# Two-layer transformer block on one core: attention batches in turns, later loads, value buffers with fixed columns

## The edit

The batches of attention layers 0 and 1 are computed in the layer order 0 0 1 0 1 0 1 1 where they were 0 0 0 0 1 1 1 1. The loads of x from the third chunk on, of most weights and of the first experts are issued after the loads of the second quad of the first batch. In the first two chunks the split into bf16 terms moves from GpSimd to ScalarE (first term, directly from PSUM) and VectorE. In layer 2 a value buffer is used again only by quads with the same column, and is cleared and given its ones only at its first use there. VectorE's `normalise` uses another instruction, the one of the expert output's input `YN` moves to ScalarE, and waits that an earlier one covers are dropped.

```diff
+STAGES = [(0, 0), (0, 1), (1, 0), (0, 2), (1, 1), (0, 3), (1, 2), (1, 3)]
+LATE = len(STAGES)
+STAGES += [(2, b) for b in range(BATCHES)]
...
-        for a, L in enumerate(LAYERS):
...
-            for b in range(BATCHES):
+        for n, (a, b) in enumerate(STAGES):
...
+        for n, (a, b, j) in enumerate(self.values):
+            k = (b * QUADS + j) // 2
+            v = n % VSLOTS if a < 2 else 2 * (k % 3) if j % 2 == 0 else 1 + 2 * (k % 2)
+            former = [q for q in range(n) if self.value_slot[q] == v]
...
+def lead_in(a, c):
+    return a == 0 and c < 2
...
 (SyncE)
-            for c in range(1, CHUNKS):
-                sp.dma_start(X[:, tiles(c), :], x_v[:, tiles(c), :]).then_inc(x_in[c], 16)
-                if c == 1:
-                    weights([n for n in w if n not in FIRST], w_in)
-            for name, t in experts0.items():
-                sp.dma_start(t, t_in[name]).then_inc(e_in[0], 16)
+            sp.dma_start(X[:, tiles(1), :], x_v[:, tiles(1), :]).then_inc(x_in[1], 16)
...
+                if kind == "LD" and step[1:] == (0, 0, 0, 1):
+                    for c in range(2, CHUNKS):
+                        sp.dma_start(X[:, tiles(c), :], x_v[:, tiles(c), :]).then_inc(x_in[c], 16)
...
 (GpSimd, pad_values)
-                step_done(pool.memset(VG[:, v, :, :, :], 0.0))
...
-                pool.memset(VG[:, v, :, :, col + L.hd:col + L.hd + 1], 1.0)
+                if a < 2 or TB.values[former][0] < 2:
+                    step_done(pool.memset(VG[:, v, :, :, :], 0.0))
+                    pool.memset(VG[:, v, :, :, col + L.hd:col + L.hd + 1], 1.0)
...
 (GpSimd, split_parts)
+                if part == 0 and lead_in(a, c):
...
+                    pool.tensor_tensor(sq, f, f, ALU.mult).then_inc(squared, 1)
+                    return
...
 (ScalarE, expo)
-                if TB.units_before(e):
+                if TB.units_before(e) > (TB.units_before(e - 1) if e else 0):
                     act.wait_ge(summed, TB.units_before(e))
...
 (ScalarE, P2)
+                    if a == 0:
+                        act.wait_ge(filled, BANK[step])
+                        if k > 1:
+                            act.wait_ge(stored[0], 128 * (k - 1))
+                        act.activation(PT[:, 0, 0, :], PS[:, BG, :], ACT.Copy).then_inc(split, 1)
...
 (ScalarE, Y0)
+                    if m == 0:
+                        act.wait_ge(shifted, SHIFTS.index((1, c)) + 1)
+                        if c:
+                            act.wait_ge(finished[0], c)
+                        for q in range(CT):
+                            t = c * CT + q
+                            last = act.activation(YN[:, q, :], X[:, t, :], ACT.Identity,
+                                                  bias=SHIFT[:, t:t + 1], scale=RSTD[0][:, t:t + 1])
+                        last.then_inc(yn_set, 1)
...
 (TensorE, products)
-                pe.wait_ge(exped, TB.exp_of[u] + 1)
-                pe.wait_ge(padded, 1 + max(TB.value_of[a, b, piece[0]] for piece in pieces))
+                n_values = 1 + max(TB.value_of[a, b, piece[0]] for piece in pieces)
+                if n_values > padded_seen[0]:
+                    pe.wait_ge(padded, n_values)
+                    padded_seen[0] = n_values
...
 (VectorE, normalise)
-                    last = v.tensor_scalar(dst[:, q, :], src(q), MEAN[k][:, t:t + 1], RSTD[k][:, t:t + 1],
-                                           ALU.subtract, ALU.mult)
+                    last = v.scalar_tensor_tensor(dst[:, q, :], src(q), MEAN[k][:, t:t + 1],
+                                                  RSTD[k][:, t:t + 1].broadcast_to([P, DIM]), ALU.subtract, ALU.mult)
...
 (VectorE, S)
+                    if part == 1:
+                        v.wait_ge(squared, k)
+                        v.wait_ge(split, 3 * k - 2)
+                        v.wait_ge(emptied, BANK["P2", a, c, 0])
+                        step_done(v.tensor_tensor(f, f, PT[:, 0, 0, :], ALU.subtract))
+                        v.tensor_copy(PT[:, 1, 0, :], f).then_inc(split, 1)
+                    if part == 2:
+                        v.wait_ge(split, 3 * k - 1)
+                        v.tensor_tensor(PT[:, 2, 0, :], f, PT[:, 1, 0, :], ALU.subtract).then_inc(split, 1)
...
 (VectorE, Y2)
                     if m == 0:
-                        step_done(normalise(0, c, YN, x_tile(c)))
+                        v.wait_ge(yn_set, c + 1)
```

More of the change, by code:

```diff
@@ L92, in __init__ @@
         self.loads, self.load_of = [], {}
-        self.first_exp, self.end_exp, self.at, self.exp_of = [], [], [], []
+        self.at, self.exp_of = [], []
         at = 0
-        for a, L in enumerate(LAYERS):
[L96 to L99, removed]
-            for b in range(BATCHES):
[L101 to L107, removed]
+        for n, (a, b) in enumerate(STAGES):
+            L, blocks = LAYERS[a], []
+            if n == LATE:
+                at, self.phase_end = 0, [len(self.exps)]
+            for half in range(2):
+                for g in range(QUADS // L.pair):
+                    start = len(self.units)
+                    for pieces in L.run_units(half, range(g * L.pair, (g + 1) * L.pair)):
+                        blocks += [(len(self.units), h) for h in range(QH)]
+                        self.units.append((a, b, half, pieces, len(self.runs)))
+                    self.runs.append((a, b, half, g, start, len(self.units)))
             for k in range(0, len(blocks), EXPB[a]):
-                for n, (u, h) in enumerate(blocks[k:k + EXPB[a]]):
+                for i, (u, h) in enumerate(blocks[k:k + EXPB[a]]):
                     if h == 0:
-                        self.at.append((at + k + n) % RINGS[a])
+                        self.at.append((at + k + i) % RINGS[a])
                     if h == QH - 1:
@@ L115, in __init__ @@
             at += -(-len(blocks) // EXPB[a]) * EXPB[a]
-            self.end_exp.append(len(self.exps))
+        self.phase_end.append(len(self.exps))
         where = {blk: e for e, (a, at, blocks) in enumerate(self.exps) for blk in blocks}
@@ L124, in __init__ @@
                 self.loads[self.load_of[key]][2] = where[u, QH - 1]
-        self.values = [(a, b, j) for a in range(len(LAYERS)) for b in range(BATCHES) for j in range(QUADS)]
+        self.values = [(a, b, j) for a, b in STAGES for j in range(QUADS)]
         self.value_of = {v: k for k, v in enumerate(self.values)}
@@ L130, in __init__ @@
                 self.value_end[self.value_of[a, b, j]] = u
+        self.value_slot, self.slot_before = [], []
+        for n, (a, b, j) in enumerate(self.values):
+            k = (b * QUADS + j) // 2
+            v = n % VSLOTS if a < 2 else 2 * (k % 3) if j % 2 == 0 else 1 + 2 * (k % 2)
+            former = [q for q in range(n) if self.value_slot[q] == v]
+            self.slot_before.append(former[-1] if former else None)
+            self.value_slot.append(v)
         self.diagonals = [u for u in range(len(self.units)) if any(p[4] for p in self.units[u][3])]
@@ L155 @@
 TB = Tables()
-PHASES = ((0, TB.end_exp[1]), (TB.first_exp[2], TB.end_exp[2]))
+PHASES = ((0, TB.phase_end[0]), (TB.phase_end[0], TB.phase_end[1]))
 RUNS_BY = {}
@@ L177, in spread_of @@
         return 0, 0
+    if kind == "S" and lead_in(*step[1:3]):
+        return (4, 0) if step[3] else (0, 5)
     return dve.get(kind, 0), 6 if kind == "R" and step[3] == 4 else pool.get(kind, 0)
@@ L198, in chain @@
         if a == 0:
-            add(("Q", a, c, 0), *([(("N", pa, pc), 0)] if prev else []))
+            add(("Q", a, c, 0), *([(("N", pa, pc), 0)] if prev else []), *([(("LD", 0, 0, 0, 1), 10)] if c == 2 else []))
         elif a != 2:
@@ L229, in order @@
         after = [(("P3", a, 2 * b), 6), (("P3", a, 2 * b + 1), 6)]
-        if n >= VSLOTS:
-            after.append((("products", TB.value_end[n - VSLOTS]), 0))
+        if TB.slot_before[n] is not None:
+            after.append((("products", TB.value_end[TB.slot_before[n]]), 0))
         if n:
@@ L352 @@
         BANK[step_] = len(BANK) + 1
+SHIFTS = [(1, s[2]) if s[0] == "Q" else (2, s[2]) for s in ORDER
+          if s[0] == "Q" and s[1] == 1 and s[3] == 3 or s[0] == "Y3" and s[3] == 3]
 _e = [s[1:] for s in ORDER if s[0] == "E"]
@@ L461, in build_program @@
         shifted = sem("shift_set")
+        yn_set = sem("experts_input_normalised")
         squared = sem("squares_done")
@@ L491, in evicts_on_act @@
         def evicts_on_act(a, c):
-            return a == 2 or (a == 0 and c < 2)
+            return a == 2 or lead_in(a, c)
         def new_quads(e):
@@ L501, in slot @@
             return EXPB[a] * (e % SLOTS[a])
-        NEW = [new_quads(e) for e in range(TB.end_exp[-1])]
+        NEW = [new_quads(e) for e in range(TB.phase_end[-1])]
         def starts_batch(n):
@@ L562, in _ @@
                       .then_inc(kq_in[k], 16)
+                if kind == "LD" and step[1:] == (0, 0, 0, 1):
+                    for c in range(2, CHUNKS):
```

(55 more changed lines are left out.)

## The computation

```python
x = L0_attn_x                                   # (4, 1024, 128), float32
x = x + _layernorm(_L0_attn_ref(_layernorm(x), Wq, Wk, Wv, Wo, bo))       # attention 0: 16 heads of 4
x = x + _layernorm(_L0_ffn_ref(_layernorm(x), ...))
#   _L0_ffn_ref(hs): attention 1 (16 heads of 4) -> mla_out; top 2 of 8 experts (width 256) on mla_out;
#                    returns hs + 0.3 * moe_out
x = x + _layernorm(_L1_attn_ref(_layernorm(x), ...))                      # attention 2: 16 heads of 8, causal
x = x + _layernorm(_L1_ffn_ref(_layernorm(x), ...))                       # top 4 of 16 experts (width 176) + shared
```

## Where the time went without the edit

| what | value |
|---|---|
| time, median of 3 runs | 2163.87 us (2163.75 to 2164.91) |
| profiled execution: its own time, its span | 2163.5 us, 2160.8 us |
| busy: TensorE, ScalarE, VectorE, GpSimd | 1934.0, 1454.7, 898.6, 531.9 us |
| 60 to 80 us: TensorE, ScalarE busy | 18.45, 19.28 of 20 us |
| 200 to 1000 us: TensorE, ScalarE busy | 705.5, 777.1 of 800 us |
| 1200 to 1300 us: TensorE busy, granted clock | 83.40 of 100 us, 0.86 |
| 1300 to 1400 us: TensorE, ScalarE busy, granted clock | 78.95, 78.04 of 100 us, 0.93 |
| 1700 to 2161 us: TensorE busy | 450.57 of 461 us |

### Its profile

One profiled execution on the slowest core, in us unless ns is written; L12 is line 12 of the kernel. 1 busy time (PEld: TensorE's weight loads), 2 busy tenths in 40 slices (PEclk: granted clock), 3 DMA queues, 4 the chain that ended last, 5 costly groups with the idle time before them and its releaser, 6 DMA issues.

```text
span 2160.8 us, 30683 instructions
## 1 busy us (share of the span) xinstructions
PE 1934.0 (90%) x11228; PEld 664.7 (31%) x11228; DVE 898.6 (42%) x2748; ACT 1454.7 (67%) x1403; POOL 531.9 (25%) x590
## 2 busy tenths in 40 slices
PE   4898898898888888889989976988899999999998
PEld 1122222222212122213434432323324444444443
DVE  5144433222201010103777774466666653444433
ACT  2999999999999999996434436988982222222221
POOL 3121221111100000000041223533324444444443
PEclk9999999999999999999999988999999999999999
DMA  5221222111111011000021123422500000000000
GB/s 169 57 62 50 62 56 59 47 50 45 48 31 30 23 31 31 23 23 1 1 96 65 39 78 99 128 72 94 182 30 1 1 5 5 5 5 5 5 0 10
DMA packets 84648, 98.73 MB, mean 46 GB/s; under 512 B 8800, under 2 KB 67424, under 8 KB 83808
## 3 DMA queue, kind: packets, MB, share of 16 engines
q1 hardware_dynamic: 84448, 96.06, 15.3%
HBM read 60.38 MB, written 35.65 MB: 44 GB/s over the span
## 4 chain that ended last, share of the span: by engine, by line
PE 54%; ACT 20%; issue 14%; DVE 8%; DMA 1%; POOL 1%; SPq 1%; DVEq 0%; ACTq 0%; POOLq 0%
ACT PR L665 20%; PE PS L860 12%; PE PS L824 10%; PE PS L843 8%; PE PS L844 8%; PE PS L806 5%; PE PS L838 5%; PE PS L747 2%; DVE YN L1012 2%; PE PS L905 1%; DMA QG<-q_rows 1%; DVE TMP L1004 1%; DVE PR L1305 1%; PE PS L911 1%; DVE OSB L1057 1%
## 5 line engine op out<-in xcount | busy, mean ns | idle before, releaser
L665 ACT ACTIVATE PR<-PS 128x1536 f32<-128x1536 f32 (+1 forms) x972 | 1194.6, 1401 | 71.8 <-PE PS L806 70.4
L824 PE MATMUL PS<-PR,VG 128*32 128x512 f32 (+3 forms) x5632 | 705.4, 579 | 28.7 <-POOL PR L627 16.1
L806 PE MATMUL PS<-QG,KG 32*128 32x512 bf16 (+4 forms) x2816 | 373.2, 373 | 118.8 <-ACT PR L665 100.7
L729 ACT ACTIVATE PR<-PS 128x512 f32<-128x512 f32 x200 | 119.3, 597 | 392.9 <-PE PS L844 392.8
L860 PE MATMUL PS<-PR,MW 128*128 128x512 f32 x656 | 341.3, 603 | 25.0 <-DVE PR L1305 25.0
L655 POOL TENSOR_TENSOR PR<-PR,WT 128x512 f32<-128x512 f32 x176 | 226.6, 1288 | 289.9 <-DVE PR L1307 289.9
L806 PEld LDWEIGHTS PS<-QG,KG 32*128 32x128 bf16 (+1 forms) x2816 | 94.5, 92 | 652.2 <-ACT PR L665 538.1
L1307 DVE TENSOR_TENSOR PR<-PR,PS 128x512 f32<-128x512 f32 x200 | 137.4, 687 | 275.2 <-ACT PR L729 273.7
L1057 DVE COPY OSB<-PS 128x512 f32<-128x512 f32 x32 | 22.1, 691 | 449.5 <-PE PS L824 449.4
L843 PE MATMUL PS<-MT,MW 128*128 128x512 f32 x400 | 204.6, 593 | 1.7 <-DVE OSB L1057 1.1
L844 PE MATMUL PS<-MT,MW 128*128 128x512 f32 x400 | 204.2, 592 | 0.0
(11 more groups left out here) (140 smaller groups left out, 1244.3 us busy)
## 6 DMA issues: line engine op xcount, KB each, us to landing
KG<-k_rows SPq DMA_DIRECT2D x64, 256.0 KB, 3.2
KG<-k_rows SPq DMA_DIRECT2D x32, 512.0 KB, 3.9
QG<-q_rows SPq DMA_DIRECT2D x64, 128.0 KB, 3.5
QG<-q_rows SPq DMA_DIRECT2D x32, 256.0 KB, 4.6
q_rows<-PT SPq DMA_DIRECT2D x16, 192.0 KB, 2.8
k_rows<-PT SPq DMA_DIRECT2D x16, 192.0 KB, 2.8
q_rows<-PT SPq DMA_DIRECT2D x24, 128.0 KB, 2.5
k_rows<-PT SPq DMA_DIRECT2D x24, 128.0 KB, 2.4
```

The lines of the kernel that those rows point to most:

```text
L665: act.activation(PR[:, at:at + n, :], PS[:, bank:bank + n, :], ACT.Exp, scale=LAYERS[a].scale).then_inc(exped, 1)
L729: act.activation(h, PS[:, 2 * (i % 2), :], ACT.Silu).then_inc(act_done[1], 1)
L806: last = pe.matmul(PS[:, slot(e) + n, col:col + CHUNK - off], KG[k][r0:r0 + rows, h // L.hps, kt * P:(kt + 1) * P], QG[k][r0:r0 + rows, h ...
L824: last = pe.matmul(PS[32 * h:32 * h + 32, ACC, off:CHUNK], VG[:, v, kt, h, :], PR[:, (TB.at[u] + h) % RINGS[a], col:col + CHUNK - off], st ...
```

## On the chip

New time over old: 1.0016, so close to no change.

The changed kernel took 2167.25 us (median of 14 runs, 2164.24 to 2169.18) where the kernel before took 2163.81 us in the same rounds: a ratio of 1.0016 with a 95% interval of 1.0008 to 1.0023. Nothing of the forecast 48 us came; the kernel became 3.4 us slower. The profiled execution took 2164.24 us, with a span of 2162.5 us.

A forecast was written before the change was run, and what follows sets the result against it. Limits differed by phase: SyncE and memory queues at the start, TensorE in the experts, ScalarE nearly full in layers 0 and 1. Terms 11 + 27 + 6 + 4 = 48 us took 2164 to 2116 us, range 2098 to 2138.

The forecast's parts named there:

- the experts' term of 27 us: First experts: with YN on ScalarE, nearly all 25.0 us of TensorE's wait behind VectorE's gating returns, some 4 us from clock.
- The start: 11 us forecast: Start: moving loads behind the second quad makes stores earlier and quicker and the second split shorter, saving about 11 us.
- the late loads would all fall under exponentials: Start: the loads put off behind the second quad run under exponentials; part of the 11 us saving.
- Layer 2: 6 us forecast: Layer 2: less buffer clearing on GpSimd and the last chunk's shorter chain take 6 of 16.1 us masking wait.
- The turns: 4 us forecast: Layers 0 and 1: new batch order spreads background work, taking 4 us of ScalarE's 71.8 us idle time.
- The second experts: Second experts' stage: stays as it is, since TensorE is busy 451 of 461 us.
- The rival named ahead: Layers 0 and 1, experts: turns delay ScalarE, three 20 us waits, little won; about 2185 us; chance 0.03 slower by over 0.2%.

## Afterwards

### Why the prediction was wrong

The forecast was 2116 us (2098 to 2138) where the kernel before took 2164; 2167.25 us came. Four terms were added, 27 us in the first experts, 11 at the start, 6 in layer 2 and 4 in attention layers 0 and 1, and each failed in its own way.

- **The main cause: the experts' term of 27 us rested on the wrong instruction.** The step that failed was that with `YN` on ScalarE nearly all of TensorE's 25.0 us of waiting behind VectorE's gating would come back. The chain of waits showed pieces on `YN` that took over 2 us each on VectorE. Two instructions normalise into `YN`: one normalises the experts' input (`YN<-X`) and one their output (`YN<-YN`). The chain's row names only the line and the output tile, and the helper gives both the same line. The change moved the input's. In the kernel before those 32 pieces took 0.335 to 0.345 us each; the slow ones were 24 of the output's 32. The experts went from 302.5 to 299.8 us, and with the input's pieces put back on VectorE they still took 299.8 us. With the output's moved to ScalarE as well the changed kernel took 2144.91 us, and the kernel before with that single edit 2144.93 us, a ratio of 0.991. So the mechanism was nearly right, but the change does not touch the place.
- **The size of that term was near in part by luck.** Where 27 us were forecast, the edit at the right place gave 19 to 22 us. The forecast counted about 23 us of waiting and 4 us of clock. With the output's pieces moved in the kernel before, the wait behind gating fell by 16.7 us (25.0 to 8.3; what is left stands behind gating products that are slow beside GpSimd too), and the higher clock (0.99 for 0.94) took 10.4 us off TensorE's busy time in the experts. But in layer 2 the clock then fell (0.94 for 0.96) and 6.2 us of that went back, so that in the whole the clock gave about the 4 us forecast.
- **The other form of the instruction helped little.** `normalise` now has a second tensor as input where it had a scalar per row. The slow pieces stay slow. Each of the 24, before and after, ends shortly behind the end of a GpSimd instruction (0.08 us before, 0.15 us after): VectorE does one piece per GpSimd instruction, whatever that takes. Where GpSimd cleared a buffer next, the old form took 3.17 us, through the clearing, and the new one 2.28 us, past it. In sum the 24 pieces took 42.6 us before and 41.1 us after, which is part of the 2.7 us that the experts gained; the rest was not isolated by a run, and executions of the same experts' code differ by 1.6 us. The Trainium skill, SBUF — State Buffer, section "SBUF: two separate sides", calls the pair of ports that VectorE and GpSimd share "an exclusive lock, not a bandwidth split", taken by VectorE instructions in a two-port mode or with two inputs in SBUF, the latter only against GpSimd instructions that read SBUF. By that rule, and if the old form ran in a two-port mode, which no view shows, both forms collide and only the clearing is escaped; the traces agree, with 2.28 us for 3.17.
- **The start: 11 us forecast, 1.9 us came.** The first chunk's stores did begin 5.0 us earlier (14.11 for 19.06 us) and the slow one took 2.40 us where it took 7.55, both as forecast, and the last store of the second chunk was issued 8.2 us earlier (29.83 for 38.02 us). The step that failed was that the late loads would all fall under exponentials. The third chunk's statistics stand on VectorE ahead of the bound on which the first scores depend, and their x was now loaded only behind the first two quads of q and k: VectorE waited 8.64 us. With two more chunks of x loaded at once the first scores came at 36.2 us and the kernel took 2160.63 us, a ratio of 0.9985 where the change has 1.0016. The first batch then took 3.1 us longer than before (123.3 for 120.2), most of it in its first 28 us, and used up what the start had won. Neither the early x (124.1) nor the former order of batches (122.7) cured it. The trace has a likely cause, which no run isolates. In the kernel before, the third chunk of x was normalised at 34.2 us, while the first scores were still waiting, and transposed at 38.7 us. The change also ties the third chunk's statistics to the loads of the second quad in the table of steps (a line that the diff above leaves out); with it this chunk is normalised at 44.6 and transposed at 48.3 us, between the first scores. ScalarE's idle time in those 28 us is 4.3 us in four gaps, each behind TensorE, where it was 1.8 us in three.
- **Layer 2: 6 us forecast, it became 1.8 us longer.** The wait for GpSimd's masking did give its 6 us (10.0 for 16.1), and the first six eighths of layer 2 fell from 253.1 to 248.4 us. The step that failed is that nothing else in layer 2 would change. The seventh eighth took 44.0 us for 37.6. The load of the second experts' weights is tied to the last value buffer; it now came right ahead of the loads of two quads of q and k, and TensorE waited 7.9 us for one that took 14.7 us to land. With the weights loaded after the last of q and k that wait was gone, the seventh eighth took 36.8 us, and the kernel took 2156.05 us, a ratio of 0.9961 (part of which goes with a higher clock in four of its five runs). Before the change there was a load of 12.5 us at the same place, but TensorE waited only 0.5 us for it. The prediction had not looked at it.
- **The turns: 4 us forecast, none came.** ScalarE was full in either order. With the former order the kernel took 2164.8 us, and the seven later batches 826.6 us for 827.2. Most of ScalarE's idle time that was counted on lay at the start and in layer 2. The four exponentials that no longer span batches were overlooked.
- **The second experts** stayed as they were (534.6 and 534.7 us), as forecast. The rival named ahead, three waits of 20 us at the turns and little won in the experts, with about 2185 us, was no better: from 165 to 1000 us ScalarE never waited more than 1.1 us for scores. Its sum does not come out either: 60 us and the 27 us of the experts on top of 2116 us would be 2203.

The sum by stretches nearly closes with the spans: 1.9 us less at the start, 4.3 us more in layers 0 and 1, 2.7 us less in the experts and 1.8 us more in layer 2 make 1.5 us more, with 1.7 us between the spans (2160.8 and 2162.5). The timed medians differ by 3.4 us; the trace does not show the rest.

### What to carry to other kernels

When a helper writes one tile from several places, identify the slow instances by their input tiles and by their greatest duration, not by line and output tile, before counting on moving them. When loads are put off, follow every engine's program order up to the first consumer: one put-off input that stands in order ahead of urgent work can take most of the gain (here 6.2 of 8.1 us to the first scores). And when a stage gets faster, look at which large loads its events trigger, and what small load then lands behind them. And when a stage's waits go, read the clock in the next stage too: part of what was won can go back there.

### What the runs showed of the hardware

- VectorE beside GpSimd's split is not slowed in proportion: in these rows it does one instruction per GpSimd instruction. A 0.35 us normalising piece took 1.12, 2.28, 1.17 and 2.28 us beside GpSimd instructions of 1.50, 2.13, 1.04 and 2.12 us, and a 0.69 us gating product 1.53 to 2.49 us. The pieces end 0.08 or 0.15 us behind the end of a GpSimd instruction, the slow gating products 0.55 us behind it. ScalarE's pieces of the same size took 0.48 to 0.50 us beside the same split. Few large VectorE instructions should therefore lose less there than many small ones; no run tried it.
- TensorE's clock sank where it had waited: the granted clock was 0.98 and 0.97 in 1000 to 1100 and 1100 to 1200 us in the kernels whose longest waits behind gating were 4.5 and 3.6 us, with products of 1222 ns for 592, and 1.00 in both stretches when the longest was 1.8 us. 1.00 is the level of 2.4 GHz, and a product of twice the time ran at 1.2 GHz.
